# The skip term of a state-space scan as a summand in TensorE's PSUM sum, instead of a VectorE pass

## The diff under test

ScalarE multiplies u by the skip weight in place, once the last ordinary reader (dt * u) has run, right after decay units 6, 7, 22 and 23. TensorE transposes the scaled u into the same PSUM bank, as one more summand, after the sum of the tile's fifth pair of states. VectorE's two instructions at the end of a tile become one, the gate product, which now reads the PSUM bank itself; the wait before the output product follows.

```diff
@@ ScalarE, scan_part
                 for unit in range(NU):
                     yield
                     decay_unit(turn, unit)
+                    c = unit_of(unit)[2]
+                    if unit % (2 * NPAIR) in (NPAIR - 2, NPAIR - 1):
+                        act.wait_ge(sv.sem, sv.named(turn, f"dtu{c}"))
+                        marked(f"skip{c}", sa.step(a.activation(u[:, c], u[:, c], ACT.Copy, scale=skip[:, c:c + 1]).then_inc(sa.sem, 1)))
@@ VectorE, y_of
                 dve.wait_ge(A.ready.sem, A.filled_at(turn, ("y", c)))
-                d.scalar_tensor_tensor(dtu[:, c], u[:, c], skip[:, c:c + 1], A.bank(("y", c)), ALU.mult, ALU.add).then_inc(A.freed_sem(("y", c)), 1)
-                dve.wait_ge(A.freed_sem(("y", c)), A.freed_at(turn, ("y", c)))
-                marked(f"y{c}", sv.step(d.tensor_tensor(dtu[:, c], dtu[:, c], sgate[:, c], ALU.mult).then_inc(sv.sem, 1)))
+                d.tensor_tensor(dtu[:, c], A.bank(("y", c)), sgate[:, c], ALU.mult).then_inc(A.freed_sem(("y", c)), 1)
@@ TensorE, scan_part
                     m.then_inc(unit_summed.sem, 1)
+                    if pair == NPAIR // 2:
+                        pe.wait_ge(sa.sem, sa.named(turn, f"skip{c}"))
+                        for t in range(NT):
+                            t_.matmul(A.bank(("yT", c))[:, t * P:(t + 1) * P], u[:, c, t * P:(t + 1) * P], ident[:, :], is_transpose=True,
+                                      start=False, stop=False, skip_group_check=True)
@@
                 yield
-                pe.wait_ge(sv.sem, sv.named(turn, f"y{NCT - 1}"))
+                pe.wait_ge(A.freed_sem(("y", NCT - 1)), A.freed_at(turn, ("y", NCT - 1)))
                 yield from token_product(A, turn, "out", dtu, m_out, HID, NCT)
```

## What the kernel has to compute

```python
hs = silu(conv(hidden))                      # 512 channels
dt = softplus(rms(dt) @ dt_proj_w + dt_proj_b)
dA = exp(dt[..., None] * A)                  # 16 states per channel
dBu = (dt * u)[..., None] * Bm[:, :, None, :]
# over time t:  s = dA_t * s + dBu_t ;  y_t = sum_n s[:, n] * C_t[n]
y = y + u * D_param                          # u = hs; the skip term
y = y * silu(gate)
return y @ out_proj_w
```

## Where the time went without the edit

| | before |
|---|---|
| median of 3 runs | 3040.29 us (3028.61 to 3044.45) |
| profiled execution | 3040.46 us, span 3038.6 us |
| TensorE (PE) busy | 2391.4 us, 79% |
| VectorE (DVE) busy | 2165.4 us, 71% |
| ScalarE (ACT) busy | 1379.7 us, 45% |
| GpSimd (POOL) busy | 582.5 us, 19% |
| scan, multiply by C, drive on VectorE | 586.0, 312.1 and 310.6 us, 256 instructions each |
| transposes of the state sum on TensorE | 327.9 us, 2048 instructions |

### One profiled run, no edit

One profiled execution on the slowest core, in us unless ns is written; L12 is line 12 of the kernel. 1 busy time (PEld: TensorE's weight loads), 2 busy tenths in 40 slices (PEclk: granted clock), 3 DMA queues, 4 the chain that ended last, 5 costly groups with the idle time before them and its releaser, 6 DMA issues. The chain is left out here.

```text
span 3038.6 us, 36517 instructions
## 1 busy us (share of the span) xinstructions
PE 2391.4 (79%) x12305; PEld 1434.5 (47%) x12305; DVE 2165.4 (71%) x3017; ACT 1379.7 (45%) x2217; POOL 582.5 (19%) x569
## 2 busy tenths in 40 slices
PE   4448887889788978897889788977897788987991
PEld 2334454535453545354535453545444533555771
DVE  3984897489848994899489948994899531254566
ACT  5323654366535653565356535663565304332330
POOL 4000100120132013201320132013201220135551
PEclk8558897899889988998899889988998769998995
DMA  2320331023202320132023201420132631464657
GB/s 101 118 76 7 100 116 49 14 92 122 68 27 80 130 72 27 67 131 84 27 66 122 94 27 59 129 94 27 54 128 93 153 107 64 147 195 139 189 163 296
DMA packets 136229, 292.85 MB, mean 96 GB/s; under 512 B 14288, under 2 KB 79200, under 8 KB 135792
## 3 DMA queue, kind: packets, MB, share of 16 engines
q1 hardware_dynamic: 122224, 251.96, 25.8%
q0 software_dynamic: 13824, 38.55, 3.5%
HBM read 220.91 MB, written 69.54 MB: 96 GB/s over the span
## 5 line engine op out<-in xcount | busy, mean ns | idle before, releaser
L1367 DVE TENSOR_TENSOR_SCAN scan<-scan 128x1024 f32<-128x1024 f32 x256 | 586.0, 2289 | 34.4 <-ACT scan L1097 26.4
L2047 PE MATMUL bank<-ident,scan 128*128 128x128 f32 x2048 | 327.9, 316 | 169.2 <-DVE scan L1376 158.4
L1097 ACT ACTIVATE scan<-scan 128x511 f32<-128x511 f32 x512 | 337.2, 713 | 164.2 <-DVE scan L1367 163.5
L2047 PEld LDWEIGHTS bank<-ident,scan 128*128 128x128 f32 x2048 | 274.0, 163 | 260.4 <-DVE scan L1376 157.1
L1399 DVE TENSOR_TENSOR scan<-scan 128x1024 f32<-128x1024 f32 x256 | 310.6, 1213 | 32.6 <-PE bank L2047 31.6
L1376 DVE TENSOR_TENSOR scan<-scan 128x1024 f32<-128x1024 f32 x256 | 312.1, 1219 | 7.8 <-DVE rest L1579 7.5
L1541 DVE TENSOR_REDUCE rest<-bank 128x2 f32<-128x1024 f32 (+3 forms) x176 | 196.5, 1126 | 96.3 <-PE bank L2118 78.9
L1936 PE MATMUL bank<-hT,wslot 128*128 128x512 f32 x512 | 246.9, 607 | 0.0
L819 POOL DMA_INDIRECT rows_dram<-stage,slot_at x128 | 171.5, 1340 | 364.6 <-DVE scan L1367 307.3
L1144 ACT ACTIVATE rest<-bank 128x2048 f32<-128x2048 f32 (+3 forms) x128 | 158.2, 1236 | 147.3 <-PE bank L2138 147.3
L2113 PE MATMUL bank<-rest 32*128 32x384 f32 (+3 forms) x1024 | 197.7, 490 | 2.3 <-DVE rest L1541 1.7
(11 more groups left out here) (341 smaller groups left out, 4200.6 us busy)
## 6 DMA issues: line engine op xcount, KB each, us to landing
scan<-bc_dram SPq DMA_DIRECT2D x256, 512.0 KB, 3.8
wslot<-wt SPq DMA_DIRECT2D x64, 384.0 KB, 3.7
rows_dram<-pad SPq DMA_DIRECT2D x32, 670.0 KB
scan<-y_dram SPq DMA_DIRECT2D x32, 512.0 KB, 10.2
rest<-rows_dram SPq DMA_DIRECT2D x108, 134.0 KB
scan<-rows_dram SPq DMA_DIRECT2D x52, 134.0 KB
scan<-wt SPq DMA_DIRECT2D x4, 1536.0 KB
xa<-x SPq DMA_DIRECT2D x8, 512.0 KB, 3.8
```

Source lines behind the costliest of these rows:

```text
L1097: i = a.activation(decay[:, unit % 2, n, 1:], dt[:, c, 1:], ACT.Exp, scale=a_neg[:, c, 2 * pair + n:2 * pair + n + 1])
L1367: d.tensor_tensor_scan(flat, decay[:, unit % 2].rearrange("p n t -> p (n t)"), flat, 0.0, ALU.mult, ALU.add).then_inc(decay_used.sem, 1)
L2047: m = t_.matmul(A.bank(("yT", c))[:, t * P:(t + 1) * P], drive[:, unit % NDRIVE, n, t * P:(t + 1) * P], ident[:, :], is_transpose=True, st ...
```

## On the chip

New time over old: 1.0197, so slower.

| | before | after |
|---|---|---|
| median | 3037.82 us (3028.61 to 3049.46) | 3097.58 us (3095.02 to 3101.49) |
| span of the profiled execution | 3038.6 us | 3098.5 us |
| PE, DVE, ACT busy | 2391.4, 2165.4, 1379.7 us | 2451.6, 2143.3, 1397.2 us |
| mean granted TensorE clock | 0.861 | 0.846 |

The change makes the kernel slower: ratio 1.0197, 95% interval 1.0181 to 1.0213. VectorE lost 22 us of work as it should. TensorE gained 60 us of busy time, over three times what 128 more transposes take (17.4 us by the row of eight in 1.09 us).

The account below looks back on a forecast made before the run. In the middle turns TensorE was taken to limit at least as much as VectorE. Gains of 6 x 0.4 plus about 5 us for the first turn and last scan's end, some 7 us, gave 3033 us, range 3017 to 3048.

Parts of the forecast that it names:

- likeliest no change: Whole kernel: a time within 0.5% of before, chance 0.60; faster by over 0.5% had 0.27, slower 0.13.
- the strongest way to slower: VectorE's gain hidden everywhere, transposes lengthening TensorE-bound stretches by their full 17 us: 3057 us; slower had chance 0.13.
- the price of the transposes at a fixed clock: TensorE, every tile: four more transposes cost 0.55 us a tile, 2.2 us a turn, 17 us in all.
- ScalarE has room: ScalarE, each tile: one more pass of about 0.60 us fits, standing several units ahead of its reader.
- VectorE's saving: VectorE's tile ends: about 0.78 us saved four times a turn, 3.1 us a turn, 25 us in all.
- about 3.1 us came back as forecast: First turn, which runs alone: most of 3.1 us counted as gain.
- most of another 3.1 us was forecast: Last scan's end: most of 3.1 us counted as gain.
- 0.4 us a turn was forecast: First two tiles, six middle turns: 0.4 of 1.55 us counted, since TensorE limits at least as much as VectorE.
- gave nothing there either, as forecast: Last two tiles, six middle turns: shorter VectorE chain hidden behind TensorE's other product of 16 matmuls, so no gain.

Follow-up runs that it names:

- VectorE's part alone: Changed kernel without the skip term: no ScalarE pass on u, no added transposes, tile end still one gate product; 3024.98 us, 0.9976 of the kernel before.

## Looking back

### Why the prediction failed

The prediction was 3033 us, likeliest no change, with 3057 us as the strongest way to slower. The kernel took 3097.6 us, 2.0% more than before, and so more than that way allowed. In what follows the scan of a sequence has 32 units of VectorE work, the first half for channel tiles 0 and 1, the second for tiles 2 and 3. A turn, or stretch, is one such scan beside the rest of the work of the sequence before it; there are seven (1 to 7). The early transposes are the eight that the change adds behind units 8 and 9, the late ones the eight behind units 24 and 25.

**The main cause.** The change moves the times at which TensorE's granted clock is at its lower level, so that in every turn it is low while TensorE forms the output product of the linear attention. There VectorE waits for TensorE, through ScalarE. Before the change the clock granted in the product's first 9.4 us is 1.00 (2.4 GHz) in a middle turn, after it 0.50 (1.2 GHz); a group of eight 64x64 matmuls takes 1.11 instead of 0.68 us, and the gap between two neighbouring scans of VectorE grows from 6.76 to about 13.9 us. That is 7.0 to 7.2 us in each of six turns and 1.1 us in the first, which was slow already before the change: 43.8 of the 58.0 us by which the last scan is late. The proof by experiment: with all instructions of the change kept, and only the late transposes put four units further on, the granted clock in the product is 1.00 again in all seven turns and the kernel takes 3049.8 us.

**The step of the prediction that failed** is the price of the transposes at a fixed clock. Eight transposes were taken at 1.09 us, a figure of the full clock, and their worst case was their own time, 17 us in all. Their own time was overrated, if anything: at the early transposes the scans fall back by about 0.65 us a turn, and by 0.87 us at the late ones where these were put four units further on, not by 1.1 each. Left out was that the granted clock itself can change with what TensorE is given, and with it the time of work that the change does not touch. In the 14.9 us ahead of the product the mean clock was 0.77 before and 0.96 after, and in the product it was 1.00 before and 0.50 after. The row that warned was in the trace of before: the same eight transposes took 1.09 us at 1445.64 and 1.97 us at 1451.16,

```profile
1451.16 1.97 PE L2047 MATMUL bank<-ident,scan 128*128 128x128 f32 x8 [2.06 <-DVE scan L1376]
```

and one turn of the kernel before had the slow product already, with a gap of 14.23 instead of 6.76 us.

**What tips the clock** is settled in part. The late transposes are enough: with the change made for the last two tiles alone all seven turns had the slow product (3108.4 us), and with neither transposes nor ScalarE pass none had (3025.0 us). They are not needed: with the change for the first two tiles alone five of seven turns had it (3079.7 us), with the ScalarE pass alone three of seven (3068.1 us). In these two kernels turns of identical instructions go either way, and one turn of the kernel before went the slow way. What tells them apart is in the traces: about 16 us ahead of the scan of unit 29, which starts within 1 us of the product, the clock rises. Without added transposes behind units 24 and 25, all 26 turns with the rise at least 16.34 us ahead saw the clock fall once more before the product, which then ran fast, and all 9 with the rise at most 16.03 us ahead saw it stay up and fall just ahead of the product, which then ran slow. With the transposes there, in the whole change and in that for the last two tiles alone, it stayed up and then fell in all 14 turns, in seven of them though the rise came 16.34 to 16.76 us ahead. So the late transposes act on the clock by themselves, and apart from them less than 0.5 us in the place of the rise goes with 7 us of time. That small delays from earlier in the turn set this place is an inference; what sets it was not isolated.

The Trainium skill, on its page "TensorE: Matmul & The Clock Gate", in "What's actually happening" of Part 1, tells of the two levels and says that for modelling the ramp penalty is under 1% of a typical kernel's span. The two levels agree with this trace. Spells of low clock in the middle of the kernel cost more than that here: 43.8 us of 3098.5 us are 1.4%, and they are only the difference between two placings of the low clock.

**"ScalarE has room"** was wrong at one place. Its added pass, 0.71 us and not the 0.60 us reckoned, stands for tiles 0 and 1 among the softmax passes, where TensorE waits for ScalarE. The delay there and a short spell of low clock behind it go with 1.8 to 2.1 us between units 8 and 9 in stretches 3 to 7, 10.5 us over the trace. A kernel with the pass and without the transposes loses 1.4 to 2.1 us there in these turns, one with neither at most 0.1 us. But one without added work ahead of unit 22 loses 1.4 to 1.6 us there as well, so most of it can come without the early pass, by the clock alone. What the delay costs by itself was not separated. The timeline of the changed kernel has the pass ahead of the exponentials, and the next transposes at the lower clock:

```profile
1312.31 0.72 ACT L1085 ACTIVATE scan<-scan 128x512 f32<-128x512 f32 x1
...
1316.67 0.71 ACT L1085 ACTIVATE scan<-scan 128x512 f32<-128x512 f32 x1
...
1321.97 1.97 PE L2049 MATMUL bank<-ident,scan 128*128 128x128 f32 x8
```

The pass brought no table loads: ScalarE's loads ahead of the decays are 64 before and after. This agrees with the Trainium skill's page "ScalarE: Activation LUTs", section "Table sets: the hidden batching unit", by which copy is in every set.

**VectorE's saving** was priced rightly, 0.78 us a tile, and its use slightly overrated. In the first scan, which runs alone, about 3.1 us came back as forecast (scans 1.6 us earlier after the first two tiles, 3.08 us at the start of the next). Behind the last scan most of another 3.1 us was forecast and nothing came: from the start of its last unit's scan to the addition behind its output product it is 23.68 us before and 23.62 after, though VectorE's end is 1.5 us shorter. In the middle turns 0.4 us a turn was forecast and nothing came: with VectorE's part alone, 0.78 us gained at unit 19 are given back at unit 20, in waits for ScalarE's decays and SiLU. The end of tiles 2 and 3 gave nothing there either, as forecast: TensorE begins the scan's output product only behind the 16 matmuls of another. The whole kernel with VectorE's part alone is 0.24% faster than before (0.9976, interval 0.9961 to 0.9991). In the traced executions its lead at the last scan is 18.3 us: 7.5 us are the one slow product that it does not have, 7.2 us it leads at the start of stretch 1 and 3.5 us more come by unit 24 of that stretch. VectorE's saving accounts for 3.1 us of the 7.2; the spells of low clock lie elsewhere there too, and what they cost was not separated.

### What to carry to other kernels

Price a change to TensorE's work by what stands next to it, not only by its own time. Look for stretches whose mean granted clock lies between the two levels and for the same matmul with two durations, then ask which product on the chain would be caught if the low spell moved. A few added or moved matmuls can cost or give back many times their own time (here 7.2 us a turn for eight transposes of about 1.1 us); when a change that should be neutral costs whole per cents, first put its TensorE part some units earlier or later. Work taken from a busy engine is worth nothing where its next instruction waits for another engine's chain.

### What the runs showed of the hardware

- One instruction stream, two outcomes: in the kernel with the ScalarE pass alone the product ran slow in stretches 3, 5 and 7 and fast in 1, 2, 4 and 6, with gaps of 13.98 to 14.19 against 6.75 to 6.76 us. Other kernels are very regular from stretch 4 on, counted from the last scan of one stretch to that of the next: the kernel before repeats every 307.2 us, the changed one every 317.3 to 317.6 us, and the one with the late transposes moved every 310.6 to 310.8 us.
- A small shift in time decides between the two: without the late transposes, a rise of the clock 16.34 us or more ahead of the scan of unit 29 went with the fast product 26 times of 26, one 16.03 us or less ahead with the slow product 9 times of 9.
- A busy TensorE was not at once given the full clock: after the change, in stretch 4, it was busy 18.06 of 18.10 us at a mean clock of 0.55:

```profile
1457.90:1476.00 18.10, 18.06 (x94) 11.69 (x94) 10.64 (x13) 3.19 (x8) 0.00 (x0) 0.55 0.00 1
```

- At the lower clock small matmuls do not take double: eight 64x64 took 1.11 against 0.68 us, eight 128x128 transposes 1.97 against 1.09 us.
